# Adapter products over 80 partitions: weighted and summed adapters, selected before the cross loop

### What does this kernel compute?

```python
    def _L0_ffn_ref(x, weight, bias, lora_A, lora_B, lora_start_indices):
        y = jnp.einsum('bsd,od->bso', x, weight) + bias
        B = x.shape[0]
        seg = jnp.searchsorted(lora_start_indices, jnp.arange(B), side='right') - 1
        adapter_idx = jnp.clip(seg - 1, 0, lora_A.shape[0] - 1)
        A = lora_A[adapter_idx]        # 3 adapters: A is 16 x 512
        Bw = lora_B[adapter_idx]       # 512 x 16
        lo = jnp.einsum('bsr,bor->bso', jnp.einsum('bsd,brd->bsr', x, A), Bw) * LORA_SCALE
        use_lora = (seg > 0)[:, None, None]
        return y + jnp.where(use_lora, lo, jnp.zeros((), dtype=y.dtype))
    x = x + _L0_attn_ref(_layernorm(x, axis=-1), ...)
    x = x + _L0_xattn_ref(_layernorm(x, axis=-1), ctx_4096, mask_BxSxS2_bk0, ...)
    x = x + _L0_ffn_ref(_layernorm(x, axis=-1), ...)
```

### Which lines change?

The three adapters now lie side by side along the free axis, 16 partitions each, and the same rows are loaded three times, from partitions 0, 32 and 64 (80 partitions). VectorE computes three coefficients, and sums the three adapters, A and B together (1,024 columns), each weighted by its coefficient. ScalarE rounds the sum to fp32r; VectorE puts the low part of A on the second copy and the low part of B on the third, so that one product over 80 partitions holds high x high, low x high and high x low. Each block has one product instead of two. The load is issued behind V 6 in the queue instead of behind Q 3. VectorE makes the selection ahead of the first scores' addition, and ScalarE makes its two copies ahead of the first exponentials; the low parts stay in pass 0 of the loop. GpSimd's zeroing of a buffer is gone.

```diff
--- before.py
+++ after.py
@@ -32,9 +32,11 @@
 XH, GH = 32, 4
 GROUPS = XH // GH
 WCOLS = EC * D
-RANK = 48
-LOW = 64
-LROWS = LOW + RANK
+RANK = 16
+ADAPTERS, SEL = 3, 2 * P * 4
+
+COPY = 32
+LROWS = 2 * COPY + RANK
 
 
 PROJ = [("K", 0), ("K", 1)]
@@ -108,12 +110,12 @@
         bias_b = sb("bias_b", [P, D])
         mask8 = sb("mask8", [P, P], U8)
         madd, valid = sb("madd", [P, P]), sb("valid", [P, 1])
-        lora_in = sb("lora_in", [LROWS, 2 * D + 2])
-        la, lb, rowc = lora_in[:, 0:D], lora_in[:, D:2 * D], lora_in[:, 2 * D:2 * D + 2]
-
-        lA, lBH, lBL = sb("lA", [LROWS, D], F32R), sb("lBH", [LROWS, D], F32R), sb("lBL", [LROWS, D], F32R)
+        lora_in = sb("lora_in", [LROWS, ADAPTERS * SEL + ADAPTERS + 1])
+        rowc = lora_in[:, ADAPTERS * SEL:ADAPTERS * SEL + ADAPTERS + 1]
+        sel = sb("sel", [LROWS, SEL])
+        lA, lB = sb("lA", [LROWS, D], F32R), sb("lB", [LROWS, D], F32R)
         st_i, st_f = sb("st_i", [LROWS, 4], I32), sb("st_f", [LROWS, 4])
-        cnt, coef = sb("cnt", [LROWS, 5]), sb("coef", [LROWS, 1])
+        cnt, coef = sb("cnt", [LROWS, 5]), sb("coef", [LROWS, ADAPTERS])
 
 
         ones = madd
@@ -171,8 +173,8 @@
         c_s, c_add, c_max, c_exp, c_rec, c_rv, c_norm, c_t, c_pt, c_pv, c_ohi, c_olo, c_out = (sem(n) for n in (
             "c_scores", "c_added", "c_max", "c_exp", "c_recip", "c_recip_valid", "c_norm", "c_transposed", "c_pt_evac",
             "c_pv", "c_ohigh", "c_olow", "c_out"))
-        co, co_done, l_zero, l_hi, l_lo, l_mm, weff_done = (sem(n) for n in (
-            "coef", "lora_scaled", "lora_zeroed", "lora_high", "lora_low", "lora_mm", "weff_done"))
+        co, co_done, l_hi, l_lo, l_mm, weff_done = (sem(n) for n in (
+            "coef", "lora_selected", "lora_high", "lora_low", "lora_mm", "weff_done"))
         bias_add, f_y, f_o = sem("bias_added"), sem("ffn_mm"), sem("ffn_sum")
         out_evac, c_half, c_res = sem("out_evacuated"), sem("c_out_of_columns"), sem("c_residual")
         ones_set, w_sum, f_sum, shift_done, f_shift = (sem(n) for n in (
@@ -264,7 +266,7 @@
 
                     sp.wait_ge(s_pv, g // TILES + 1)
                     sp.dma_start(pb[g][:], posbias[g]).then_inc(s_pb[g], 16)
-                if (kind, g) == ("Q", 3):
+                if (kind, g) == ("V", 6):
                     sp.dma_start(st_i[:], starts.partition_broadcast(LROWS)).then_inc(s_small, 16)
                     sp.dma_start(lora_in[:], lora).then_inc(s_lora, 16)
                 if (kind, g) == ("Q", 5):
@@ -354,8 +356,7 @@
                 if e == 0:
                     pe.wait_ge(so_add, 1)
                 at_least(pe, weff_done, e)
-                mm(bL[:], chunk(lA, e, P), lBH[:], start=True, stop=False)
-                mm(bL[:], chunk(lA, e, P), lBL[:], start=False, stop=True).then_inc(l_mm, 1)
+                mm(bL[:], chunk(lA, e, P), lB[:], start=True, stop=True).then_inc(l_mm, 1)
 
             def self_turn():
 
@@ -640,6 +641,9 @@
             high("V", 7)
             turned_out("Q", 0)
             turned_out("Q", 1)
+            act.wait_ge(co_done, ADAPTERS)
+            copy(lA[:], sel[:, 0:D]).then_inc(l_hi, 1)
+            copy(lB[:], sel[:, D:2 * D]).then_inc(l_hi, 1)
 
             def c_exps(g):
                 act.wait_ge(c_max, g + 1)
@@ -659,12 +663,6 @@
             highs = [(), (), (("O", 1),), (("O", 2),), (("O", 3), ("O", 4)), ()]
             for g in range(GROUPS - 2):
                 c_exps(g)
-                if g == 0:
-
-                    act.wait_ge(s_lora, 16)
-                    copy(lA[:], la).then_inc(l_hi, 1)
-                    act.wait_ge(co_done, 1)
-                    copy(lBH[:], lb).then_inc(l_hi, 1)
                 if g == 1:
                     high("O", 0)
                 turned_out("Q", g + 2)
@@ -832,14 +830,20 @@
                 dve.wait_ge(co, 2)
                 v.tensor_reduce(cnt[:, 4:5], cnt[:, 0:4], AX.X, ALU.add).then_inc(co, 1)
                 dve.wait_ge(co, 3)
-                v.tensor_scalar(coef[:], cnt[:, 4:5], rowc[:, 1:2], None, ALU.is_equal).then_inc(co, 1)
+                v.tensor_scalar(coef[:], rowc[:, 1:ADAPTERS + 1], cnt[:, 4:5], None, ALU.is_equal).then_inc(co, 1)
                 dve.wait_ge(co, 4)
-                v.tensor_scalar(lb, lb, coef[:, 0:1], None, ALU.mult).then_inc(co_done, 1)
-                dve.wait_ge(l_hi, 1)
-                v.tensor_tensor(lA[LOW:LROWS], la[LOW:LROWS], lA[LOW:LROWS].bitcast(F32), ALU.subtract).then_inc(l_lo, 1)
-                dve.wait_ge(l_hi, 2)
-                dve.wait_ge(l_zero, 1)
-                v.tensor_tensor(lBL[0:RANK], lb[0:RANK], lBH[0:RANK].bitcast(F32), ALU.subtract).then_inc(l_lo, 1)
+                v.tensor_scalar(sel[:], lora_in[:, 0:SEL], coef[:, 0:1], None, ALU.mult).then_inc(co_done, 1)
+                for k in range(1, ADAPTERS):
+                    dve.wait_ge(co_done, k)
+                    v.scalar_tensor_tensor(out=sel[:], in0=lora_in[:, k * SEL:(k + 1) * SEL], scalar=coef[:, k:k + 1],
+                                           in1=sel[:], op0=ALU.mult, op1=ALU.add).then_inc(co_done, 1)
+
+            def lora_low():
+
+                for k, (t, c) in enumerate(((lA, sel[:, 0:D]), (lB, sel[:, D:2 * D]))):
+                    rows = slice((k + 1) * COPY, (k + 1) * COPY + RANK)
+                    dve.wait_ge(l_hi, k + 1)
+                    v.tensor_tensor(t[rows], c[rows], t[rows].bitcast(F32), ALU.subtract).then_inc(l_lo, 1)
 
             def c_add_max(g):
                 dve.wait_ge(c_s, g + 1)
@@ -874,6 +878,7 @@
 
             early = [(), (), (), (), (), (("O", 4),)]
             late = [(), (("O", 0),), (("O", 1),), (("O", 2),), (("O", 3),), ()]
+            lora_parts()
             c_add_max(0)
             for g in range(GROUPS - 2):
                 for w in early[g]:
@@ -887,7 +892,7 @@
                 for w in late[g]:
                     lows(*w)
                 if g == 0:
-                    lora_parts()
+                    lora_low()
                 if g >= 2:
 
                     e = g - 2
@@ -974,7 +979,6 @@
                 g_.memset(t[:], 0.0).then_inc(pad_zero, 1)
             pool.wait_ge(half_set, 1)
             rsqrt(0)
-            g_.memset(lBL[:].bitcast(F32), 0.0).then_inc(l_zero, 1)
             for g in range(5):
                 lows("V", g)
             rsqrt(1)
@@ -1078,12 +1082,13 @@
     shared = {f"in_{k}": np.ascontiguousarray(w) for k, w in shared.items()}
     per_core = []
     for c in range(CORES):
-        counts = np.stack([np.full(RANK, c), 2 + np.arange(RANK) // 16], axis=1).astype(np.float32)
-        adapters = np.concatenate([a["L0_ffn_lora_A"].reshape(RANK, D),
-                                   a["L0_ffn_lora_B"].transpose(0, 2, 1).reshape(RANK, D), counts], axis=1)
-        between = np.zeros((LOW - RANK, adapters.shape[1]), np.float32)
+        counts = np.tile(np.array([c, 2, 3, 4], np.float32), (RANK, 1))
+        low_a = a["L0_ffn_lora_A"].reshape(ADAPTERS, RANK, D)
+        low_b = a["L0_ffn_lora_B"].transpose(0, 2, 1).reshape(ADAPTERS, RANK, D)
+        adapters = np.concatenate([np.concatenate([low_a[k], low_b[k]], axis=1) for k in range(ADAPTERS)] + [counts], axis=1)
+        between = np.zeros((COPY - RANK, adapters.shape[1]), np.float32)
         own = {"x": a["x"][c], "ctxt": on_partitions(a["ctx_4096"][c].T), "mask": a["mask_BxSxS2_bk0"][c],
-               "lora": np.concatenate([adapters, between, adapters])}
+               "lora": np.concatenate([adapters, between, adapters, between, adapters])}
         per_core.append({**shared, **{f"in_{k}": np.ascontiguousarray(w) for k, w in own.items()}})
 
     nc = bacc.Bacc("TRN2", target_bir_lowering=False, num_devices=1, dynamic_dma_scratch_size=1024)
```

### Where does the old version spend its time?

One profiled execution on the slowest core, in us unless ns is written; L12 is line 12 of the kernel. 1 busy time (PEld: TensorE's weight loads), 2 busy tenths in 40 slices (PEclk: granted clock), 3 DMA queues, 4 the chain that ended last, 5 costly groups with the idle time before them and its releaser, 6 DMA issues.

```text
span 163.9 us, 2868 instructions; the slowest of 8 cores (161.8 to 163.9 us)
## 1 busy us (share of the span) xinstructions
PE 151.7 (93%) x1064; PEld 129.9 (79%) x1064; DVE 100.2 (61%) x164; ACT 75.4 (46%) x195; POOL 77.7 (47%) x69
## 2 busy tenths in 40 slices
PE   0279899999999999999999999999999999999893
PEld 0134799989698967697779999979999997887872
DVE  0401819758854561479940368797576598999543
ACT  3011248966938433209001428927191797691010
POOL 4200005060606060098970051969565699799940
PEclk9999999999999999999999999999999999999999
DMA  5899999999999998499999999999999992000001
GB/s 133 207 312 343 331 337 334 335 327 333 334 279 300 304 339 308 136 228 286 293 330 266 360 321 320 340 328 326 331 332 312 331 270 27 4 0 2 0 0 64
DMA packets 12654, 41.20 MB, mean 251 GB/s; under 512 B 1648, under 2 KB 2032, under 8 KB 12512
## 3 DMA queue, kind: packets, MB, share of 16 engines
q1 hardware_dynamic: 12640, 41.02, 79.9%
HBM read 40.75 MB, written 0.26 MB: 250 GB/s over the span
## 4 chain that ended last, share of the span: by engine, by line
PE 73%; DVE 13%; POOL 6%; DMA 5%; issue 2%; SPq 0%; DVEq 0%
PE bank L327 33%; PE bank L316 6%; DVE WL L234 6%; DMA ring<-in_wSQ 5%; PE bank L454 4%; POOL WL L234 4%; PE bank L287 4%; PE bank L480 3%; PE bank L306 3%; PE bank L493 2%; PE bank L499 2%; PE bank L560 2%; PE bank L496 2%; PE bank L299 2%; PE bank L302 2%
## 5 line engine op out<-in xcount | busy, mean ns | idle before, releaser
L234 POOL TENSOR_TENSOR WL<-ring,WH 128x512 fp32r<-128x512 f32 x32 | 47.8, 1516 | 44.5 <-ACT WH L576 44.5
L234 DVE TENSOR_TENSOR WL<-ring,WH 128x512 fp32r<-128x512 f32 x32 | 33.6, 1076 | 1.5 <-ACT WH L576 1.5
L576 ACT ACTIVATE WH<-ring 128x1024 fp32r<-128x1024 f32 x32 | 31.7, 1049 | 0.0
L327 PEld LDWEIGHTS bank<-cT,ring 128*128 128x128 f32 x256 | 29.3, 192 | 1.0 <-issue 0.8
L327 PE MATMUL bank<-cT,ring 128*128 128x128 f32 x256 | 30.1, 276 | 0.0
L327 PE MATMUL bank<-xT,ring 128*128 128x128 f32 x256 | 29.8, 275 | 0.0
L327 PEld LDWEIGHTS bank<-xT,ring 128*128 128x128 f32 x256 | 29.4, 192 | 0.6 <-DVE V L709 0.3
L969 POOL TENSOR_TENSOR cP<-cP,crec 128x512 f32<-128x512 f32 x8 | 8.7, 1086 | 21.4 <-DVE crec L858 21.3
L576 ACT ACTIVATE KT<-bank 128x512 f32<-128x512 f32 x8 | 4.8, 599 | 20.3 <-PE bank L327 20.1
L604 ACT ACTIVATE sP<-sP,smax 128x128 f32<-128x128 f32 x32 | 12.4, 390 | 2.7 <-DVE smax L721 2.6
L648 ACT ACTIVATE cP<-cP,cmax 128x128 f32<-128x128 f32 x32 | 12.4, 391 | 1.9 <-DVE cmax L850 1.8
(11 more groups left out here) (119 smaller groups left out, 226.4 us busy)
## 6 DMA issues: line engine op xcount, KB each, us to landing
ring<-in_wK SPq DMA_DIRECT2D x16, 512.0 KB, 14.7
ring<-in_wV SPq DMA_DIRECT2D x16, 512.0 KB, 13.2
ring<-in_wQ SPq DMA_DIRECT2D x16, 512.0 KB, 12.5
ring<-in_wO SPq DMA_DIRECT2D x16, 512.0 KB, 15.3
pb<-in_posbias SPq DMA_DIRECT2D x8, 256.0 KB, 13.2
ring<-in_wSQ SPq DMA_DIRECT2D x2, 512.0 KB, 7.9
ring<-in_wSO SPq DMA_DIRECT2D x2, 512.0 KB, 15.0
ffn_w<-in_ffn SPq DMA_DIRECT2D x1, 1024.0 KB, 19.7
```

The costliest lines, as they stand in the source:

```text
L234: e_.tensor_tensor(chunk(WL[j % SETS], e, n), chunk(r, e, n), chunk(WH[j % SETS], e, n).bitcast(F32), ALU.subtract)\
L327: i = mm(chunk(out, h, P), chunk(r, e)[:, h * P:(h + 1) * P], chunk(rhs, e, P), start=(e, h) == (0, 0), stop=(e, h) == (EC - 1, GH - 1))
L576: return nc.scalar.activation(dst, src, ACT.Copy)
```

### How fast was the old version?

| | before |
|---|---|
| median of 3 runs | 166.25 us (166.08 to 166.29) |
| profiled execution | 166.35 us, span 163.9 us on the slowest core (161.8 to 163.9) |
| granted TensorE clock | 1.0 on the slowest core (0.999 to 1.0) |
| TensorE busy | 151.7 us, 93% |
| VectorE / ScalarE / GpSimd busy | 100.2 / 75.4 / 77.7 us |
| DMA | 41.20 MB, mean 251 GB/s |
| chain that ended last | PE 73%, DVE 13%, POOL 6%, DMA 5%, issue 2% |

### What was expected?

TensorE was taken as the bound from 83.3 to 138.9 us. Products (0.94 us) plus idle time (0.24 us) gave a gain of about 1.2 us: 165.1 us, between 164.6 and 165.9 us.

### Did it help?

Run time went down by 0.5%.

The kernel after the change takes 165.58 us (median of 10 runs) against 166.23 us before (10 runs). The ratio is 0.995, with a 95% interval of 0.9927 to 0.9973: a gain of about 0.8 us, between 0.45 and 1.21 us.

A forecast was written before the change was run, and what follows sets the result against it.

The forecast's parts named there:

- The first term: In the four adapter blocks of the cross loop: one TensorE product fewer in each takes 0.94 us off the path.
- The second term: Start of the cross loop: earlier selection ends ScalarE's 3.59 us wait, and with it 0.24 us of idle TensorE.
- What was added: VectorE's passes (at most 4.1 us, plus about 1 us) fit 7.54 us of idleness; ScalarE's copies (1.3 us) fit 1.80 us.
- The rival: The larger load delays V 7 or the first Q loads by its full 3.0 us: 168.0 us; given little chance.
- the later loads would come over 1 us earlier: In the DMA queue: with the adapter load moved ahead of V 7, loads behind it come over 1 us earlier.

### Why the prediction came out right, and what its sum had wrong

The time lay inside the predicted range and the kernel became faster, as forecast. Forecast was a gain of 1.2 us, from two terms; the loop gained 1.0 us (0.9 us on one core), and the time fell by 0.8 us (0.45 to 1.21 us). Both terms were the right mechanisms, and both were mis-sized, in opposite directions (0.94 us for 0.5 to 0.6 us, and 0.24 us for 0.4 to 0.5 us). That the sum came so near the 1.0 us is in part luck: the two errors took each other back.

**The main cause.** Two things of about equal weight shortened the cross loop from 49.5 to 48.5 us, read as the stage from its first to its last score product. One fewer adapter product per block gave 0.5 to 0.6 us: with the second product left out of the kernel before, the stage from the first to the last score product fell to 48.9 to 49.0 us; with a second one put back into the kernel after, it rose to 49.0 to 49.1 us. The selection ahead of the loop gave 0.4 to 0.5 us: moved alone, with the old layout and two products, it brought the stage to 49.0 to 49.1 us. The two add up to the whole.

**The first term: four products at 0.23 to 0.25 us, 0.94 us, all on the path.** The step that was wrong is "all on the path": the four measured 0.5 to 0.6 us. The chain of the kernel before did run over TensorE through all four products, but a chain shows only the last releaser, not how close the next one stood. In passes 2 and 3 the products counted in full (0.4 to 0.5 us for the two); in passes 4 and 5 the next engines stood right behind. Ahead of the values product of pass 5 TensorE already had no margin over VectorE's PT copy, the copy of the turned softmax values that this product reads: before the change its weight load stood idle for 0.41 us there, and for 0.65 us after the change, so the 0.24 us of the third block's product became waiting. The fourth block's went the same way: the transposes behind it waited for GpSimd's normalisation, and their weight load stood idle for 0.36 us after the change. Behind the values product of pass 4, ScalarE, VectorE and GpSimd have a row of work that no adapter product moves. In GpSimd's row, from the start of its first split to that of the normalisation, 8.05 us before (129.43 to 137.48 us) are 8.06 us after (128.40 to 136.46 us). For TensorE that makes 12.14 us from the weights of pass 4's values product to those of pass 5's transposes, before and after alike. Put back in the last two blocks only, the second product cost 0.1 us in place of the 0.46 us that two of them last.

What holds VectorE there is GpSimd. With VectorE's 0.68 us addition cut to 0.15 us, its next two splits grew from 2.85 to 3.38 us and the loop stayed at 48.5 us. With a GpSimd addition cut from 1.72 to 0.64 us as well, the splits took 2.29 us, and the loop fell to 47.8 to 47.9 us. GpSimd's cut alone was not run, so its share is not known. One such split of 128x512 takes 0.68 us where nothing holds it up, and up to 1.76 us in this row, beside GpSimd's. The Trainium skill, SBUF — State Buffer, section "Who interferes with whom", says that a VectorE instruction with two inputs in SBUF contends with a GpSimd instruction that reads SBUF, and that the one that comes second is blocked until the other is done. The trace agrees: the splits (two SBUF inputs) take up whatever time is freed ahead of them, 0.53 us here, and the PT copy behind them starts 0.47 to 0.48 us after the end of GpSimd's addition, whether that lasts 1.72 or 0.64 us.

**The second term: 0.24 us of idle TensorE at the third scores.** It measured 0.4 to 0.5 us. The pieces are 0.10 us net around the third scores, since the next values product took back 0.17 of the 0.27 us, and 0.35 us one pass later. I looked for the wait's effect only at the QT copy behind it. ScalarE was also late with everything after it: the exponentials of the second group began at 99.80 us (core 7) and begin at 97.33 us now (core 1, whose loop starts within 0.1 us of the other's), so OT, the splits and the PT copy of the next pass come sooner, and TensorE no longer waits ahead of that pass's values product (1.24 us with its gap, now 0.89 us). An engine held up by 3.59 us hands its lateness on through its own order of work, and TensorE meets it where its margin ends.

**What was added fits beside the path**, as forecast. VectorE's three passes over 1,024 columns took 0.75 + 2 x 1.28 = 3.31 us against the bound of 4.1 us, the small steps before them 1.7 us against about 1 us, and VectorE still idled 2.48 us before the first scores' addition. ScalarE's copies took 0.62 us each, and it still waited 0.71 us before the first exponential.

**The larger load.** The rival was that 961 KB put ahead of V 7 would delay the projections by up to 3.0 us (168.0 us in all). It did not happen: the DMA engines' share from 65 to 70 us rose from 0.48 to 0.97 on core 7, and TensorE came to the Q projections at 83.20 us on core 1 after the change and at 83.31 us on core 7 before it, two cores whose first cross-attention projections (K 0) began at 19.00 and 19.07 us. The forecast that the later loads would come over 1 us earlier did not come true: the first Q loads were issued at 67.31 us on that core 1 and at 67.41 us on that core 7, and the Q loads took a median of 13.6 to 17.0 us from issue to landing, by core, where it had been 11.1 to 13.0 us. TensorE waited for none of them; on two cores GpSimd waited 1.2 and 1.4 us for a load of the position bias after the change, which it did not before, and the stage was 48.5 us there too.

**Why the time shows 0.8 us and not 1.0 us.** The interval holds both. In one execution the cores reach the loop up to 2.0 us apart (0.8 us by the landing of the first weights, the rest by the products right behind it), and the slowest one is timed; an effect of 1.0 us needs the stage lengths of the traces to be seen clearly.

### What carries over to other kernels?

Work taken from the engine at the head of the chain gives its full time only up to the next engine's wall. Before summing, look in each pass at the margin between the bound engine and the engines that feed it, and count a pass without margin as zero. A wait on an engine that is off the path is worth looking up further down: what stands behind it in that engine's order is late as well. When VectorE and GpSimd share a stretch, shortening a VectorE instruction ahead of its two-input instructions can bring nothing (0.53 us shorter here, and nothing won); shortening the GpSimd one with it by 1.08 us took 1.09 us each off GpSimd's row and VectorE's splits.

### What did the runs show of the hardware?

Two things I had not expected, both in these runs' numbers. The duration that the trace gives a VectorE subtraction of two SBUF tiles of 128x512 includes its wait for GpSimd, so it runs from 0.68 to 1.79 us, and time freed ahead of it appears as a longer record of the same instruction. And the number of partitions changes nothing in these operations: an adapter product starts 0.23 us after the one before it with 112 partitions and with 80, and a subtraction over 16 partitions and 512 columns took 0.68 us, as over 48 (0.69 us) and, undisturbed, over 128 (0.68 us).
